# Attention: score products split into two 64-row halves of the array, issued between the two halves of the search; one bank per search product

## The chip, the cores and the metric

The program runs on one core of one Trainium2 chip (trn2). The metric is the time of one execution in microseconds (us) on the device. The kernel before takes 1336.98 us, the median of three runs (1336.76 to 1342.62).

## The reference

Two transformer layers over one sequence of 2048 tokens of width 128: a recurrent memory layer with an eight-expert feed-forward layer, then an attention layer with a ternary feed-forward layer as its gate. The change touches only the attention, in essence this:

```
q, k, v = x @ Wq.T + bq, x @ Wk.T + bk, x @ Wv.T + bv      # 2048 x 128
# the reshape makes 16 "heads" of 2048 positions x 8 numbers each
att = softmax(einsum('nqd,nkd->nqk', q, k))                 # 16 x 2048 x 2048
out = einsum('nqk,nkd->nqd', att + batch_pos, v)
```

So each head has a 2048 x 2048 table of scores, each a dot product of only 8 numbers, and a softmax over each row of it.

## The kernel before, in words

Matmuls run in bf16 here, and precision is kept by parts: each fp32 number of q and k is written as a sum of three bf16 numbers, and the nine pairs of parts (`PAIRS`) are laid one under the other. A head's queries (tile `qb`) and keys (tile `kb`) so have 9 x 8 = 72 rows (`ROWS`) of 2048 columns. Three more rows (`KR` = 75) subtract each query's maximum: the queries' rows 72 to 74 hold minus the maximum in three parts, the keys' rows hold ones. A second copy of the first eight pairs lies in rows 64 to 127 of the "twin" tiles `qs` and `ks`, so that a matmul that needs 64 rows can use either half of the 128-row array.

A head takes two passes. The **search** finds each query's largest score roughly, from eight of the nine pairs (64 rows): `search` (lines 1572 to 1578) issues two matmuls, one in the lower half of the array (`kb`, `qb`, rows 0 to 63), one in the upper half (`ks`, `qs`, rows 64 to 127), for 128 queries by 2 x 512 keys, into two neighbouring PSUM banks. VectorE (DVE) then takes the maximum over 1024 numbers (`largest`, L1696). A head has 32 such steps. The **score pass** computes 64 units of 128 keys by 512 queries with all 75 rows (`scores`, L1587, one matmul over the full array), ScalarE (ACT) takes the exponential (L1679) into `prob`, and four units at a time are multiplied with the values (`values`, L1627, four fp32 matmuls side by side in 32-column strips, adding up over a half head in the last bank).

PSUM has eight banks: `MR` = 2 search pairs take four, `ER` = 3 score units take three, the output has one (`OB`).

The order on TensorE (PE) is written out by hand (lines 1631 to 1657). In step s of head j stand: one search pair (for the head that comes next or after next, `item`), two score units, `ER` units ahead of ACT, and in every odd step one `values`. Twice a head an output half is turned (L1593, four fp32 transposes), once the maxima (L1582). Each instruction waits on counting semaphores for the bank that it writes: a search pair for DVE, a score unit for ACT. DVE's own extra work in a head is the sums (L1708), the reciprocal (L1713), the output (L1717), the final maximum (`nmx`, L1699) and the copy of the turned maxima (`nmT`, L1702); GpSimd (POOL) splits the maxima into three parts (L1766 to L1775), and SyncE (SP), whose queue issues all DMAs, brings them into `qb` (`load_maxima`, L1544, L1546) and loads the head after next (`load_head`, L1422). Four heads stand in one turn of a loop (`NTURN` = 4 turns). Ahead of the loop PE and DVE make the first 12 search steps of head 1 (`AHEAD`). Banks are taken round, so where the number of units of a turn isn't a multiple of `ER`, `score_slot_before` names the last unit of the turn that used the bank.

Of the kernel before, what the change touches and what calls it, by code (L numbers as in the profile page):

```python
# [28 lines left out]
DH = 8  # L29
# [5 lines left out]
KR = ROWS + 3  # L35
HPT = 4
TWIN = 64
ROW_LOADS = [16 * 2 * len(PAIRS), 16 * 2 * (TWIN // DH)]
# [130 lines left out]
def memory_and_ffn_phase(nc, whole, ctx, sb, sem, ps, c, w, keep, state, nlast, d):  # L169
# [234 lines left out]
    def _(sp):  # L404
# [55 lines left out]
        sp.dma_start(keep["ones_row"].rearrange("j (c t) -> (j c) t", c=NC), one[:]).then_inc(zero_stored, 16)  # L460
# [15 lines left out]
        sp.wait_ge(zero_stored, 48)  # L476
# [4 lines left out]
        for j in range(2):  # L481
            sp.dma_start(keep["kb"][j][ROWS:KR, :], keep["ones_row"]).then_inc(ones_placed, 16)
# [11 lines left out]
        sp.wait_ge(ones_placed, 32)  # L494
# [937 lines left out]
def attention_phase(nc, ctx, sb, sem, ps, c, keep):  # L1432
# [7 lines left out]
    ER = 3  # L1440
    MR = 2
    EB, OB = 2 * MR, 2 * MR + ER
# [27 lines left out]
    def slots_of(j):  # L1470

        names = []
        for s in SR:
            names.append(f"mx{j}.{s}")
            names += [f"mT{j}"] if s == TURN else []
            names += [f"oT{j}{half}" for half in range(2) if s == OUT[half]]
        return names
# [20 lines left out]
    def pe_names(j):  # L1498
        names = []
        for s in SR:  # L1500
            names.append(f"mx{j}.{s}")
            names += [f"st{j}.{2*s+ER+n}" for n in range(2)]
            if s % 2:
                names.append(f"av{j}.{s//2}")
            names += [f"mT{j}"] if s == TURN else []
            names += [f"oT{j}{half}" for half in range(2) if s == OUT[half]]
        return names

    def dve_names(j):
        names = []  # L1510
        for s in SR:
            names.append(f"mx{j}.{s}")
# [29 lines left out]
    def load_maxima(sp, j, count):  # L1542

        sp.dma_start(keep["max_row"].rearrange("j (c t) -> c j t", c=NC), nms[:]).then_inc(max_stored, 16)  # L1544
        sp.wait_ge(max_stored, count)
        sp.dma_start(qb[j][ROWS:KR, :], keep["max_row"]).then_inc(max_loaded[j], 16)  # L1546

    @block.sync
    def _(sp):
        for j in range(2, HPT):  # L1550
            sp.dma_start(kb[j][ROWS:KR, :], keep["ones_row"]).then_inc(ones_placed, 16)
# [12 lines left out]
        for j in JR:  # L1564
            sp.wait_ge(max_loaded[j], 16 * NTURN + (16 if j == 0 else 0))
            sp.wait_ge(qk_loaded[j], HEAD_LOADS * (NTURN + (1 if j < 2 else 0)))

    @block.tensor
    def _(pe):
        mm = nc.tensor.matmul  # L1570

        def search(buf, t, bank):

            f, pair = divmod(t, 2)
            mm(ps[:, bank, :], qb[buf][0:TWIN, f * P:(f + 1) * P],  # L1575
               kb[buf][0:TWIN, pair * 1024:pair * 1024 + 512], start=True, stop=True)
            return mm(ps[:, bank + 1, :], qs[buf][TWIN:P, f * P:(f + 1) * P],  # L1577
                      ks[buf][TWIN:P, pair * 1024 + 512:(pair + 1) * 1024], start=True, stop=True)
# [5 lines left out]
        def scores(j, u):  # L1584
# [13 lines left out]
        for t in range(AHEAD):  # L1598
            if t >= MR:
                pe.wait_ge(first["dve"], 2 + t - MR + 1)  # L1600
            search(1, t, 2 * (t % MR)).then_inc(first["pe"], 1)
        pe.wait_ge(max_loaded[0], 16)
        for u in range(ER):
            ins = scores(0, u)
        ins.then_inc(first["pe"], 1)
        pe.wait_ge(ones_placed, 16 * (HPT - 2))
        pe.wait_ge(first["pe"], 1 + AHEAD + 1)
        pe.sem_inc(pe_s.sem, pe_s.credit())

        with pe.Fori(0, NTURN) as m:  # L1610
            for j in JR:
                def slot_free(name):

                    k = slot_names.index(name) - MR
                    pe.wait_ge(dve_s.sem, (dve_s.now if k >= 0 else dve_s.before)(freed_by(slot_names[k]), m))
# [15 lines left out]
                for s in SR:  # L1631
# [4 lines left out]
                    slot_free(f"mx{j}.{s}")  # L1636
                    search(h % HPT, t, 2 * slot(f"mx{j}.{s}")).then_inc(*pe_s.ends(f"mx{j}.{s}"))
                    for n in (2 * s + ER, 2 * s + ER + 1):
                        hn, un = (j + n // NU) % HPT, n % NU
                        if n == NU:  # L1640

                            hold(pe, held, max_loaded[(j + 1) % HPT], m * 16 + 16 * (1 + (j + 1) // HPT))
                        hb, ub = score_slot_before(hn, un)
                        pe.wait_ge(act_s.sem, act_s.now(f"e{hb}.{ub}", m))
                        scores(hn, un).then_inc(*pe_s.ends(f"st{j}.{n}"))
# [3 lines left out]
                    if s == TURN:  # L1649
                        slot_free(f"mT{j}")  # L1650
                        pe.wait_ge(dve_s.sem, dve_s.now(f"nmx{j}", m))
                        turn_maxima(2 * slot(f"mT{j}")).then_inc(*pe_s.ends(f"mT{j}"))
                    for half in range(2):
                        if s == OUT[half]:
                            slot_free(f"oT{j}{half}")
                            pe.wait_ge(act_s.sem, act_s.now(f"oc{j}{half}", m))
                            turn_output(half, 2 * slot(f"oT{j}{half}")).then_inc(*pe_s.ends(f"oT{j}{half}"))

        pe.wait_ge(last["act"], 1)
        pe.wait_ge(dve_s.sem, dve_s.now(f"mx{HPT-1}.{NS-1}", NTURN - 1))  # L1660
        turn_output(1, 0).then_inc(last["pe"], 1)
# [28 lines left out]
    def _(dve):  # L1690
        v = nc.vector

        def largest(h, t, bank):
# [29 lines left out]
        for t in range(AHEAD):  # L1723
            dve.wait_ge(first["pe"], 1 + t + 1)
            largest(1, t, 2 * (t % MR)).then_inc(first["dve"], 1)
        dve.wait_ge(first["dve"], 2 + AHEAD)
        dve.sem_inc(dve_s.sem, dve_s.credit())

        with dve.Fori(0, NTURN) as m:
            for j in JR:  # L1730
                for s in SR:
                    h, t = item(j, s)
                    dve.wait_ge(pe_s.sem, pe_s.now(f"mx{j}.{s}", m))
                    largest(h, t, 2 * slot(f"mx{j}.{s}")).then_inc(*dve_s.ends(f"mx{j}.{s}"))
                    if s == LAST:
                        dve.wait_ge(dve_s.sem, dve_s.now(f"mx{j}.{s}", m))
                        minus_largest(j + 1, 2).then_inc(*dve_s.ends(f"nmx{j}"))
                    if s == TURN:
# [16 lines left out]
        sums(1, 0).then_inc(last["dve"], 1)  # L1755
# [6 lines left out]
    def _(pool):  # L1762
# [25 lines left out]
        with pool.Fori(0, NTURN) as m:  # L1788
            for j in JR:
# [4 lines left out]
                hold(pool, held, max_loaded[j], m * 16 + 16)  # L1794
# [192 lines left out]
def build(nc, d, out):  # L1987
    with ExitStack() as whole:
        def allocators(ctx, prefix=""):
# [11 lines left out]
                    ones_row=nc.dram_tensor("ones_row", (3, T), BF16).ap(),  # L2001
# [56 lines left out]
```

## Time and profile before

| | |
|---|---|
| median of three runs | 1336.98 us |
| profiled execution, its own time | 1345.73 us |
| its span, first to last instruction | 1343.9 us |
| busy: PE, DVE, ACT, POOL (share of the span) | 87%, 70%, 53%, 11% |
| granted TensorE clock, mean | 0.914 |
| search reductions, L1696 | 524 of 1221 ns |
| exponentials, L1679 | 1024 of 605 ns |

The span has three parts: the memory layer and both feed-forward layers up to about 490 us, the attention from about 492 to 1277 us, and the output projection. Times in a timeline row are in us from the span's start; a matmul's duration there covers its way through the array too, so the pace of matmuls is read from their starts. A row that merges several ("x2") begins with the first and lasts to the end of the last.

### The profile page before, as it was taken

The page shows a single profiled execution, that of the slowest core. Times are in us where ns is not written, and L with a number is a line of the kernel's source. Part 1 is how long each engine was busy: PE and PEld are TensorE (multiplying, and loading weights), DVE is VectorE, ACT ScalarE, POOL GpSimd, SP SyncE. Part 2 cuts the span into 40 slices and gives each one's busy share as a digit, 9 for nine tenths or more (in the row PEclk, how much of TensorE's full clock was granted, in tenths as well). Part 3 has the DMA queues.
Part 4 walks back from the last instruction along what each step waited for, and adds up shares of the span by engine and source line. Part 5 has one row for each costly group of instructions (what it writes and reads, how often), then busy time and mean ns, then how long its engine had stood idle before and what let it go on. Part 6 is the DMA issues. An engine that isn't in the chain of part 4 may idle for free. (4 is left out here: it accounts for less than half of the span.)

```text
span 1343.9 us, 22583 instructions
## 1 busy us (share of the span) xinstructions
PE 1171.0 (87%) x6812; PEld 530.1 (39%) x6812; DVE 938.1 (70%) x1335; ACT 714.2 (53%) x1338; POOL 146.1 (11%) x254
## 2 busy tenths in 40 slices
PE   4899998997767669999989999989999989999943
PEld 2887887885545342222212222212222222222232
DVE  3633545464566757888868888868888868888845
ACT  1334353432113106777766777757777767777600
POOL 3221221311102010000000000000000000000042
PEclk7899998997767868999989999989999989999966
DMA  4030103040541614314311412420441231243101
GB/s 118 3 101 1 33 19 55 1 58 1 69 60 32 81 10 34 27 16 30 35 23 14 35 20 17 34 36 2 34 34 15 23 36 15 22 34 29 39 4 31
DMA packets 183515, 42.98 MB, mean 32 GB/s; under 512 B 167296, under 2 KB 180640, under 8 KB 183407
## 3 DMA queue, kind: packets, MB, share of 16 engines
q1 hardware_dynamic: 183406, 41.56, 25.1%
q8 instruction: 65, 1.06, 0.4%
q14 instruction: 44, 0.35, 0.1%
HBM read 34.57 MB, written 6.95 MB: 31 GB/s over the span
## 5 line engine op out<-in xcount | busy, mean ns | idle before, releaser
L1696 DVE TENSOR_REDUCE mxp<-ps 128x1 f32<-128x1024 f32 x524 | 623.4, 1221 | 131.8 <-PE ps L1577 131.6
L1679 ACT ACTIVATE prob<-ps 128x512 f32<-128x512 f32 x1024 | 532.8, 605 | 180.1 <-PE ps L1587 180.1
L1587 PE MATMUL ps<-qb,kb 75*128 75x512 bf16 x1027 | 321.9, 390 | 15.1 <-ACT prob L1679 11.6
L1627 PE MATMUL ps<-prob,vh 128*32 128x512 f32 x2048 | 276.1, 612 | 0.0
L1575 PE MATMUL ps<-kb,qb 64*128 64x512 bf16 x524 | 207.0, 395 | 23.9 <-DVE mxp L1696 16.0
L1577 PE MATMUL ps<-ks,qs 64*128 64x512 bf16 x524 | 207.0, 395 | 0.0
L1575 PEld LDWEIGHTS ps<-kb,qb 64*128 64x128 bf16 x524 | 48.5, 93 | 339.1 <-issue 248.5
L1587 PEld LDWEIGHTS ps<-qb,kb 75*128 75x128 bf16 x1027 | 76.3, 97 | 171.0 <-ACT prob L1679 84.6
L1188 ACT COPY lv<-ps 128x512 f32<-128x512 f32 (+1 forms) x96 | 52.6, 550 | 77.1 <-PE ps L595 77.0
L1766 POOL CAST nms<-nmT 16x128 bf16<-16x128 f32 x17 | 4.8, 283 | 720.2 <-DVE nmT L1702 720.2
L931 DVE TENSOR_TENSOR xs<-ps,xs 128x512 f32<-128x512 f32 x48 | 32.9, 685 | 63.2 <-PE ps L595 63.2
L1083 DVE TENSOR_REDUCE mxp<-ps 128x1 f32<-128x1024 f32 x32 | 39.1, 1223 | 41.9 <-PE ps L779 41.9
L1627 PEld LDWEIGHTS ps<-prob,vh 128*32 128x32 f32 x2048 | 40.5, 108 | 66.1 <-issue 66.1
L595 PE MATMUL ps<-xs,lv 128*128 128x128 f32 x384 | 60.9, 288 | 1.3 <-DVE xs L931 1.3
L595 PEld LDWEIGHTS ps<-xs,lv 128*128 128x128 f32 x384 | 53.0, 202 | 2.6 <-DVE xs L931 1.5
L583 PE MATMUL ps<-lv 128*128 128x128 f32 x320 | 50.5, 280 | 0.0
L1577 PEld LDWEIGHTS ps<-ks,qs 64*128 64x128 bf16 x524 | 48.5, 93 | 0.0
L583 PEld LDWEIGHTS ps<-lv 128*128 128x128 f32 x320 | 42.3, 191 | 3.6 <-issue 2.7
L1245 ACT ACTIVATE gT<-ps 128x512 f32<-128x512 f32 x16 | 9.6, 597 | 57.0 <-PE ps L734 57.0
L779 PE MATMUL ps<-kb,qb 72*128 72x512 bf16 x64 | 24.7, 477 | 16.8 <-DVE mxp L1083 16.8
L586 PE MATMUL ps<-lv 128*128 128x128 f32 x256 | 39.0, 275 | 0.0
L586 PEld LDWEIGHTS ps<-lv 128*128 128x128 f32 x256 | 33.7, 192 | 0.0
(271 smaller groups left out, 1157.0 us busy)
## 6 DMA issues: line engine op xcount, KB each, us to landing
qb<-qk_parts SPq DMA_DIRECT2D x162, 32.0 KB
kb<-qk_parts SPq DMA_DIRECT2D x162, 32.0 KB
toeplitz<-rel_table SPq DMA_DIRECT2D x16, 320.0 KB, 6.0
qs<-qk_parts SPq DMA_DIRECT2D x144, 32.0 KB
ks<-qk_parts SPq DMA_DIRECT2D x144, 32.0 KB
qk_parts<-qkparts SPq DMA_DIRECT2D x16, 192.0 KB, 3.0
w1e<-in_ffn_w SPq DMA_DIRECT2D x8, 176.0 KB, 2.8
w3e<-in_ffn_w SPq DMA_DIRECT2D x8, 176.0 KB, 2.8
```

The source lines that it names most:

```text
L583: mm(out[:, s * P:(s + 1) * P], NTr[s], N[s], start=True, stop=True)
L586: mm(out[:, (2 + s) * P:(3 + s) * P], N[s], NTr[s], start=True, stop=True)
L595: ins = mm(half(SOL, i)[:, s * P:(s + 1) * P], N[s], xin, start=True, stop=True)
L931: v.tensor_tensor(xs[:, both(pair), (k + 1) % 2].rearrange("p i s a d -> p i (s a d)"), SOL[:].rearrange("p (i n) -> p i n", i=2), xin, AL ...
L1083: v.tensor_reduce(keep["mxp"][:, 0, f, pair:pair + 1], PEAK.rearrange("p a t -> p (a t)"), AX.X, ALU.max).then_inc(*dve_m.ends(f"pk{n}"))
L1188: nc.scalar.copy(lv[:, i % 2, (k + 1) % 2, 0:width].rearrange("p a t -> p (a t)"), POWER[i % 2][:, 0:width * P]).then_inc(*act_m.ends(f"lv ...
L1575: mm(ps[:, bank, :], qb[buf][0:TWIN, f * P:(f + 1) * P], kb[buf][0:TWIN, pair * 1024:pair * 1024 + 512], start=True, stop=True)
L1577: return mm(ps[:, bank + 1, :], qs[buf][TWIN:P, f * P:(f + 1) * P], ks[buf][TWIN:P, pair * 1024 + 512:(pair + 1) * 1024], start=True, stop ...
L1587: return mm(ps[:, EB + (j * NU + u) % ER, :], kb[j][0:KR, kt * P:(kt + 1) * P], qb[j][0:KR, q0:q0 + 512], start=True, stop=True)
L1627: ins = mm(ps[32 * n:32 * n + VW, OB, :], vh[:, j, kt, :], prob[:, v % RING, n, :], start=(v % HV == 0), stop=(v % HV == HV - 1))
L1679: nc.scalar.activation(prob[:, u // QUAD % RING, u % QUAD, :], ps[:, EB + (j * NU + u) % ER, :], ACT.Exp).then_inc(*act_s.ends(f"e{j}.{u}"))
L1696: return v.tensor_reduce(mxp[:, h % 2, f, pair:pair + 1], ps[:, bank:bank + 2, :].rearrange("p a t -> p (a t)"), AX.X, ALU.max)
```

## The change

Each score unit's 75 rows are split in two products that add up in the unit's bank: the "main" product over 64 rows (eight pairs), and the "rest" over the ninth pair, the three maximum rows and 22 rows of zeros (33 rows, `PR` = 97 rows in all). Even units run in the upper half of the array (main from `ks`, `qs`; rest from `kb`, `qb` rows 64 to 96), odd units in the lower half (main from `kb`, `qb`; rest from `ks`, `qs` rows 0 to 32). In a step the order is: first search product (lower), main of the even unit (upper), main of the odd unit (lower), rest of the even (upper), rest of the odd (lower), second search product (upper). The twin tiles get the ninth pair, maxima, ones and zeros too: two more row loads for each head, one more load of the maxima, three more small loads of ones and zeros for each head buffer.

Each search product now has a bank and a reduction over 512 numbers of its own. Score units get four banks (`ER` = 4, so they run four ahead), the search three single banks (`MR` = 3), the output one.

```diff
-ROW_LOADS = [16 * 2 * len(PAIRS), 16 * 2 * (TWIN // DH)]
+PR = 64 + 33
+ROW_LOADS = [16 * 2 * len(PAIRS), 16 * 2 * (TWIN // DH + 1)]
...
         for j in range(2):
-            sp.dma_start(keep["kb"][j][ROWS:KR, :], keep["ones_row"]).then_inc(ones_placed, 16)
+            sp.dma_start(keep["kb"][j][ROWS:PR, :], keep["ones_row"]).then_inc(ones_placed, 16)
+            sp.dma_start(keep["qb"][j][KR:PR, :], keep["ones_row"][KR - ROWS:]).then_inc(ones_placed, 16)
+            sp.dma_start(keep["ks"][j][ROWS - TWIN:PR - TWIN, :], keep["ones_row"]).then_inc(ones_placed, 16)
+            sp.dma_start(keep["qs"][j][KR - TWIN:PR - TWIN, :], keep["ones_row"][KR - ROWS:]).then_inc(ones_placed, 16)
...
-    for r, pair in enumerate(PAIRS[:TWIN // DH] if twin else PAIRS):
-        row = TWIN * twin + r * DH
+    for r, pair in enumerate(PAIRS):
+        row = (TWIN + r * DH) % P if twin else r * DH
...
-    ER = 3
-    MR = 2
-    EB, OB = 2 * MR, 2 * MR + ER
+    ER = 4
+    MR = 3
+    EB, SB, OB = 0, ER, ER + MR
...
         sp.dma_start(qb[j][ROWS:KR, :], keep["max_row"]).then_inc(max_loaded[j], 16)
+        sp.dma_start(qs[j][ROWS - TWIN:KR - TWIN, :], keep["max_row"]).then_inc(max_loaded[j], 16)
...
-        def search(buf, t, bank):
+        def search(buf, t, twin, bank):
 
             f, pair = divmod(t, 2)
-            mm(ps[:, bank, :], qb[buf][0:TWIN, f * P:(f + 1) * P],
-               kb[buf][0:TWIN, pair * 1024:pair * 1024 + 512], start=True, stop=True)
-            return mm(ps[:, bank + 1, :], qs[buf][TWIN:P, f * P:(f + 1) * P],
-                      ks[buf][TWIN:P, pair * 1024 + 512:(pair + 1) * 1024], start=True, stop=True)
+            k0 = pair * 1024 + twin * 512
+            rows = slice(TWIN, P) if twin else slice(0, TWIN)
+            queries, keys = (qs, ks) if twin else (qb, kb)
+            return mm(ps[:, bank, :], queries[buf][rows, f * P:(f + 1) * P], keys[buf][rows, k0:k0 + 512], start=True, stop=True)
...
-            return mm(ps[:, EB + (j * NU + u) % ER, :], kb[j][0:KR, kt * P:(kt + 1) * P], qb[j][0:KR, q0:q0 + 512],
-                      start=True, stop=True)
+            return ps[:, EB + (j * NU + u) % ER, :], slice(kt * P, (kt + 1) * P), slice(q0, q0 + 512)
+
+        def scores_main(j, u):
+            out, keys, queries = score_slot(j, u)
+            if u % 2:
+                return mm(out, kb[j][0:TWIN, keys], qb[j][0:TWIN, queries], start=True, stop=False)
+            return mm(out, ks[j][TWIN:P, keys], qs[j][TWIN:P, queries], start=True, stop=False)
+
+        def scores_rest(j, u):
+            out, keys, queries = score_slot(j, u)
+            if u % 2:
+                return mm(out, ks[j][0:PR - TWIN, keys], qs[j][0:PR - TWIN, queries], start=False, stop=True)
+            return mm(out, kb[j][TWIN:PR, keys], qb[j][TWIN:PR, queries], start=False, stop=True)
...
-                    slot_free(f"mx{j}.{s}")
-                    search(h % HPT, t, 2 * slot(f"mx{j}.{s}")).then_inc(*pe_s.ends(f"mx{j}.{s}"))
+                    slot_free(f"ma{j}.{s}")
+                    search(h % HPT, t, 0, slot(f"ma{j}.{s}")).then_inc(*pe_s.ends(f"ma{j}.{s}"))
...
+                    scores_main(h0, u0)
...
+                    scores_main(h1, u1)
+                    scores_rest(h0, u0).then_inc(*pe_s.ends(f"st{j}.{2*s+ER}"))
+                    scores_rest(h1, u1).then_inc(*pe_s.ends(f"st{j}.{2*s+ER+1}"))
+                    slot_free(f"mb{j}.{s}")
+                    search(h % HPT, t, 1, slot(f"mb{j}.{s}")).then_inc(*pe_s.ends(f"mb{j}.{s}"))
...
-            return v.tensor_reduce(mxp[:, h % 2, f, pair:pair + 1], ps[:, bank:bank + 2, :].rearrange("p a t -> p (a t)"), AX.X, ALU.max)
+            k = 2 * pair + twin
+            return v.tensor_reduce(mxp[:, h % 2, f, k:k + 1], ps[:, bank, :], AX.X, ALU.max)
```

On PE, two neighbouring steps inside a head before, an even one and an odd one with its `values`. In a row stand the line, the operation, out<-in with the tiles' names, and what it waits for (`dve_b`: DVE's counter, `act_b`: ACT's):

```order
L1615 REGISTER_ALU
L1575 MATMUL ps<-kb,qb 128x512 [waits dve_b]
L1577 MATMUL ps<-ks,qs 128x512
L1644 REGISTER_ALU
L1587 MATMUL ps<-qb,kb 128x512 [waits act_b]
L1644 REGISTER_ALU
L1587 MATMUL ps<-qb,kb 128x512 [waits act_b]
L1627 MATMUL ps<-prob,vh 32x512 x4
```

The same place in the changed program, an odd step (an even one reads the same without its last row):

```order
L1638 REGISTER_ALU
L1587 MATMUL ps<-kb,qb 128x512 [waits dve_b]
L1666 REGISTER_ALU
L1602 MATMUL ps<-qs,ks 128x512 [waits act_b]
L1669 REGISTER_ALU
L1601 MATMUL ps<-qb,kb 128x512 [waits act_b]
L1608 MATMUL ps<-qb,kb 128x512
L1607 MATMUL ps<-qs,ks 128x512
L1638 REGISTER_ALU
L1587 MATMUL ps<-ks,qs 128x512 [waits dve_b]
L1650 MATMUL ps<-prob,vh 32x512 x4
```

The second search product (L1577 before) has moved behind the scores and waits for a bank of its own; each full-array score matmul has become two half-array ones, so a step has six matmuls in place of four.

## Rows read from the trace of the kernel before

**Rows 1.** The page: engines' busy time, and the costliest group with the idle before it.

```profile
PE 1171.0 (87%) x6812; PEld 530.1 (39%) x6812; DVE 938.1 (70%) x1335; ACT 714.2 (53%) x1338; POOL 146.1 (11%) x254
...
L1696 DVE TENSOR_REDUCE mxp<-ps 128x1 f32<-128x1024 f32 x524 | 623.4, 1221 | 131.8 <-PE ps L1577 131.6
```

**Rows 2.** Busy time in one head: length, PE, PEld, DVE, ACT, POOL, clock, DMA share, GB/s.

```profile
636.52:682.70 46.18, 45.24 (x267) 11.39 (x265) 39.40 (x43) 34.23 (x66) 1.68 (x5) 1.00 0.24 26
```

**Rows 3.** Timeline of two steps: start, duration, engine, line, out<-in, count [idle before].

```profile
803.02 0.39 PE L1575 MATMUL ps<-kb,qb 64*128 64x512 bf16 x1
...
803.34 0.11 PEld L1587 LDWEIGHTS ps<-qb,kb 75*128 75x128 bf16 x2 [0.23 <-issue]
803.34 0.61 PE L1587 MATMUL ps<-qb,kb 75*128 75x512 bf16 x2
803.45 1.23 DVE L1696 TENSOR_REDUCE mxp<-ps 128x1 f32<-128x1024 f32 x1 [0.52 <-PE ps L1577]
803.77 2.06 ACT L1679 ACTIVATE prob<-ps 128x512 f32<-128x512 f32 x4 [0.77 <-PE ps L1587]
...
803.88 0.39 PE L1575 MATMUL ps<-kb,qb 64*128 64x512 bf16 x1
...
804.74 1.07 PE L1627 MATMUL ps<-prob,vh 128*32 128x512 f32 x8
805.74 0.09 PEld L1575 LDWEIGHTS ps<-kb,qb 64*128 64x128 bf16 x1 [0.84 <-issue]
```

**Rows 4.** Timeline ahead of the loop, clock 0.5: two search pairs without a wait.

```profile
493.27 0.60 PE L1575 MATMUL ps<-kb,qb 64*128 64x512 bf16 x1
...
493.28 0.11 PEld L1575 LDWEIGHTS ps<-kb,qb 64*128 64x128 bf16 x1
...
493.67 0.63 PE L1575 MATMUL ps<-kb,qb 64*128 64x512 bf16 x1
...
493.92 13.67 DVE L1696 TENSOR_REDUCE mxp<-ps 128x1 f32<-128x1024 f32 x12 [0.27 <-PE ps L1577]
```

**Rows 5.** Timeline: reductions in a row; sums; a search pair that waits for DVE.

```profile
791.36 2.36 DVE L1696 TENSOR_REDUCE mxp<-ps 128x1 f32<-128x1024 f32 x2 [0.36 <-PE ps L1577]
...
799.88 1.23 DVE L1696 TENSOR_REDUCE mxp<-ps 128x1 f32<-128x1024 f32 x1 [0.73 <-PE ps L1577]
...
801.02 0.36 DVE L1708 TENSOR_REDUCE osum<-ps 128x36 f32<-128x72 f32 x2
...
801.17 0.39 PE L1575 MATMUL ps<-kb,qb 64*128 64x512 bf16 x1 [0.35 <-DVE mxp L1696]
```

**Rows 6.** Groups of DVE with shapes kept apart: count, busy us, mean ns.

```profile
L931 DVE TENSOR_TENSOR xs<-ps,xs 128x512 f32<-128x512 f32 x48 | 32.9, 685 | 63.2 <-PE ps L595 63.2
...
L1708 DVE TENSOR_REDUCE osum<-ps 128x36 f32<-128x72 f32 x66 | 12.0, 224 | 2.8 <-PE ps L1593 2.8
```

**Rows 7.** Timeline: DVE's other work in a head.

```profile
779.74 0.20 DVE L1713 RECIPROCAL rec<-osum 128x8 f32<-128x8 f32 x1
...
781.37 0.21 DVE L1717 TENSOR_TENSOR att_all<-osum,rec 128x64 f32 x1
...
782.93 0.28 DVE L1702 COPY nmT<-ps 16x128 f32<-16x128 f32 x1 [0.21 <-PE ps L1582]
```

**Rows 8.** Timeline: the last two score units of a loop turn.

```profile
693.31 0.39 PE L1587 MATMUL ps<-qb,kb 75*128 75x512 bf16 x1
...
694.39 0.39 PE L1587 MATMUL ps<-qb,kb 75*128 75x512 bf16 x1 [0.69 <-ACT prob L1679]
```

**Rows 9.** Timeline of SP's queue: memory layer's end; a head's last load, its maxima.

```profile
377.19 3.10 SPq L441 DMA_DIRECT2D toeplitz<-rel_table  x4
431.00 2.32 SPq L421 DMA_DIRECT2D qk_parts<-qkparts  x4
...
764.87 0.35 SPq L1422 DMA_DIRECT2D ks<-qk_parts  x1
785.33 0.32 SPq L1544 DMA_DIRECT2D max_row<-nms  x1
```

More of the change, by code:

```diff
@@ L1500, in pe_names @@
         for s in SR:
-            names.append(f"mx{j}.{s}")
-            names += [f"st{j}.{2*s+ER+n}" for n in range(2)]
+            names += [f"ma{j}.{s}"] + [f"st{j}.{2*s+ER+n}" for n in range(2)] + [f"mb{j}.{s}"]
             if s % 2:
@@ L1597, in _ @@
         turn_maxima(OB).then_inc(first["pe"], 1)
[L1598 to L1602, printed above, removed]
+        for u in range(2 * AHEAD):
+            if u >= MR:
+                pe.wait_ge(first["dve"], 2 + u - MR + 1)
+            search(1, u // 2, u % 2, SB + u % MR).then_inc(first["pe"], 1)
+        pe.wait_ge(max_loaded[0], 32)
+        pe.wait_ge(ones_placed, 64 * (HPT - 2))
         for u in range(ER):
-            ins = scores(0, u)
+            scores_main(0, u)
+            ins = scores_rest(0, u)
         ins.then_inc(first["pe"], 1)
-        pe.wait_ge(ones_placed, 16 * (HPT - 2))
-        pe.wait_ge(first["pe"], 1 + AHEAD + 1)
+        pe.wait_ge(first["pe"], 1 + 2 * AHEAD + 1)
         pe.sem_inc(pe_s.sem, pe_s.credit())
@@ L1651, in _ @@
                         pe.wait_ge(dve_s.sem, dve_s.now(f"nmx{j}", m))
-                        turn_maxima(2 * slot(f"mT{j}")).then_inc(*pe_s.ends(f"mT{j}"))
+                        turn_maxima(slot(f"mT{j}")).then_inc(*pe_s.ends(f"mT{j}"))
                     for half in range(2):
@@ L1656, in _ @@
                             pe.wait_ge(act_s.sem, act_s.now(f"oc{j}{half}", m))
-                            turn_output(half, 2 * slot(f"oT{j}{half}")).then_inc(*pe_s.ends(f"oT{j}{half}"))
+                            turn_output(half, slot(f"oT{j}{half}")).then_inc(*pe_s.ends(f"oT{j}{half}"))
         pe.wait_ge(last["act"], 1)
-        pe.wait_ge(dve_s.sem, dve_s.now(f"mx{HPT-1}.{NS-1}", NTURN - 1))
-        turn_output(1, 0).then_inc(last["pe"], 1)
+        pe.wait_ge(dve_s.sem, dve_s.now(f"mb{HPT-1}.{NS-1}", NTURN - 1))
+        turn_output(1, SB).then_inc(last["pe"], 1)
     @block.scalar
@@ L1722, in _ @@
         copy_turned(OB).then_inc(first["dve"], 1)
[L1723 to L1726, printed above, removed]
+        for u in range(2 * AHEAD):
+            dve.wait_ge(first["pe"], 1 + u + 1)
+            largest(1, u // 2, u % 2, SB + u % MR).then_inc(first["dve"], 1)
+        dve.wait_ge(first["dve"], 2 + 2 * AHEAD)
         dve.sem_inc(dve_s.sem, dve_s.credit())
@@ L1732, in _ @@
                     h, t = item(j, s)
-                    dve.wait_ge(pe_s.sem, pe_s.now(f"mx{j}.{s}", m))
-                    largest(h, t, 2 * slot(f"mx{j}.{s}")).then_inc(*dve_s.ends(f"mx{j}.{s}"))
+                    for twin, name in enumerate((f"ma{j}.{s}", f"mb{j}.{s}")):
+                        dve.wait_ge(pe_s.sem, pe_s.now(name, m))
+                        largest(h, t, twin, slot(name)).then_inc(*dve_s.ends(name))
                     if s == LAST:
-                        dve.wait_ge(dve_s.sem, dve_s.now(f"mx{j}.{s}", m))
-                        minus_largest(j + 1, 2).then_inc(*dve_s.ends(f"nmx{j}"))
+                        dve.wait_ge(dve_s.sem, dve_s.now(f"mb{j}.{s}", m))
+                        minus_largest(j + 1, QB).then_inc(*dve_s.ends(f"nmx{j}"))
                     if s == TURN:
@@ L1741, in _ @@
                         dve.wait_ge(pool_s.sem, at(pool_s, "m1", m, j - 1))
-                        copy_turned(2 * slot(f"mT{j}")).then_inc(*dve_s.ends(f"nmT{j}"))
+                        copy_turned(slot(f"mT{j}")).then_inc(*dve_s.ends(f"nmT{j}"))
                     for half in range(2):
@@ L1745, in _ @@
                             dve.wait_ge(pe_s.sem, pe_s.now(f"oT{j}{half}", m))
-                            sums(half, 2 * slot(f"oT{j}{half}")).then_inc(*dve_s.ends(f"sum{j}{half}"))
+                            sums(half, slot(f"oT{j}{half}")).then_inc(*dve_s.ends(f"sum{j}{half}"))
                         if s == OUT[half] + 1:
@@ L1754, in _ @@
         dve.wait_ge(last["pe"], 1)
-        sums(1, 0).then_inc(last["dve"], 1)
+        sums(1, SB).then_inc(last["dve"], 1)
         dve.wait_ge(last["dve"], 1)
```

49 lines of the change are left out of this document (28 added, 21 removed).

## The prediction

> **What bounds the kernel now.** I read four views, in this order. The page first: PE is busy for 87% of the span, DVE for 70%, and the search reduction L1696 is DVE's largest group, 524 of 1221 ns, with 131.6 us of idle ahead of it in which it waits for PE [rows 1]. A share of the span doesn't say which engine sets the pace, so next the busy times of one head well inside the loop, from POOL's work on the maxima of one head to the same of the next: 46.18 us, of which PE is busy 45.24, DVE 39.40, ACT 34.23, at full granted clock (2.4 GHz) [rows 2]. Then the timeline of two steps, the smallest stretch that repeats. From search pair to search pair over two steps it is 805.74 - 803.02 = 2.72 us, and PE waits for nobody in it: the gaps ahead of its weight loads are put down to "issue", not to an engine. It divides into search to scores 803.34 - 803.02 = 0.32; scores to the next search 803.88 - 803.34 = 0.54; the second step the same 0.32 + 0.54 (values start at 804.74); values to the next search 1.00 [rows 3].
>
> Inside that, what is streaming and what is changing over? Two scores in a row lie 0.61 - 0.39 = 0.22 us apart, although each needs new weights: the two weight loads together take only 0.11, so the second runs under the first matmul [rows 3]. So a 512-column matmul costs a slot of 0.22. Then search to scores (0.32) is one slot, since both halves stream at once, plus 0.10, and scores to search (0.54) is two slots plus 0.10. The 0.10 appears wherever PE goes between 64-row halves, the full array and 32-column strips. Five such changes in two steps cost 0.5 of 2.72 us.
>
> DVE in the same two steps: two reductions. When the next one is ready, they follow each other by 2.36 - 1.23 = 1.13 us [rows 5], so DVE needs 2.27 of 2.72 us. ACT needs 2.06 for four exponentials [rows 3]. PE is the bound, DVE next with 0.45 to spare.
>
> **The change, part by part.**
>
> *PE.* A step has six half-array products, three in each half. If the halves run side by side, a step is three slots, 0.66, with no change of mode in it; before it was 0.32 + 0.54 = 0.86. Two steps and values: 1.32 + 0.10 + 1.00 = 2.42 us. The same number comes from taking away three of the five changes from 2.72 (2.42). That pairs of halves follow without a change-over is seen once, ahead of the loop: at half clock the second pair starts 0.40 after the first, about one slot of 512 columns at 1.2 GHz, and its weight load starts 0.01 after the first matmul [rows 4]. No row has half-array products that add up in one bank; I bound the slot by 0.22 [rows 3] below, and above by a slot plus one weight load that isn't hidden, 0.11 for two in rows 3, some 0.09 for one.
>
> *DVE.* Two reductions over 512 replace one over 1024. No row has that shape from PSUM. Two points: 72 numbers, 0.22 long and 0.36 - 0.22 = 0.14 apart; 1024 numbers, 1.22 long and 1.13 apart [rows 5, 6]. On the line between them 512 numbers are 0.14 + 440 x 0.99/952 = 0.60 apart and 0.68 long; a PSUM operation on 512 numbers has 0.685 [rows 6]. Four in two steps need 2.40 us, against 2.27 before. So DVE and PE come out almost equal (2.40 and 2.42), and the banks between them decide.
>
> *Three single search banks.* Call the two steps' search products a0, b0, a1, b1, at PE times 0, 0.44, 0.66, 1.10. A reduction starts 0.43 after its matmul's start (803.45 - 803.02 [rows 3]), and PE starts 0.06 after the end of the reduction that it waits for (801.17 against 799.88 + 1.23 [rows 5]). DVE: a0 from 0.43 to 1.11, then every 0.60. b1 needs the bank of a0, so it starts at 1.17 and not 1.10. Its own slot 0.22, change 0.10, values 1.00: the next a0 is at 2.49, its reduction can start at 2.92, and DVE is free at 0.43 + 2.40 = 2.83. So neither engine is full, and the two steps take **2.49 us**: 0.23 less. There are 16 heads of 16 such pairs of steps: 256 x 0.23 = **-58.9 us**.
>
> *What a head has besides.* 46.18 - 16 x 2.72 = 2.66 us now, from the turned outputs and maxima on PE and from waits for DVE and ACT around them. DVE's part is 2 x (0.36 + 0.20 + 0.21) for sums, reciprocal and output, 0.28 for the maxima's copy and a small reduction like the reciprocal's, 2.0 in all [rows 5, 7]. DVE now idles 46.18 - 39.40 = 6.78 us per head [rows 2], which hides them; afterwards it has 16 x 0.09 = 1.4. Late next is b1, queued on PE ahead of values, whose completion ACT's copy of the output waits for. At worst all 2.0 go on the path, at best none, since PE is away with its transposes at the same time. I take the middle, 1.0: 16 x 1.0 = **+16 us**, ends 0 and 32.
>
> *Turn ends.* At the end of each of the four turns the last score unit waits 694.39 - 693.31 = 1.08 instead of 0.22 [rows 8], because 256 units don't divide by three banks and the bank asked for is the one used just before. With four banks they do: 4 x 0.86 = **-3.4 us**.
>
> *Ahead of the loop.* 12 reductions took 13.67 us [rows 4]; 24 of 0.60 take 14.4: **+0.7 us**.
>
> *DMAs.* A head has two more row loads, 0.35 of SP's queue each, and one more maxima load. After a head's last load SP idles from 765.2 to 785.3 [rows 9], so they cost nothing; without that cover it would be some 1 us a head. In the memory layer six more small loads and four row loads stand ahead of SP's next wait, which lasts from 380.3 to 431.0 [rows 9]: nothing, and at most about 5 us if a toeplitz load behind them were due at once.
>
> Sum: -58.9 + 16 - 3.4 + 0.7 = -45.6. The profiled execution took 1345.73 us, so it would take 1300.1; it is 8.75 above the median of the runs, and by the median the forecast is 1336.98 - 45.6 = **1291 us**. Its own range: with extras of 0 it is 1275, with 32 it is 1307, and some 4 us for the slot and the reduction's pace on either side: 1271 to 1311.
>
> **Rivals.**
>
> *Weight loads in a half don't hide (slower).* A half then pays its 0.09 for each of its three products: 6 x 0.09 = 0.54 more in two steps, 2.96 instead of 2.42, against 2.72 now: 256 x 0.24 - 3.4 + 0.7 = +59, **1396 us**. It turns slower from 0.05 per product on. For it: the new order puts three products on the same half one behind the other, and no warm row shows that. Against it: both the score pair at full clock and the two search pairs at half clock load under a matmul on the same rows [rows 3, 4].
> The Trainium skill, "TensorE: Matmul & The Clock Gate", Part 3, says that a weight load overlaps with matmuls in flight only when its row group differs; by that rule this rival would come about. The trace disagrees: the second score's load uses the same 75 rows as the matmul under way, and both loads end within 0.11 [rows 3].
>
> *DVE sets the pace (slower).* If reductions of 512 don't follow each other at 0.60 but each waits for its own product, at 0.685 + 0.06 each, four are 2.98 in two steps, and all of DVE's other work is on the path: 256 x 0.26 + 32 - 3.4 = +95, **1432 us**. It decides from 2.72 / 4 = 0.68 each. Against it: where the next was ready, the long ones overlapped by 0.09 [rows 5], and by the times above only one of four has to wait for its product.
>
> *Half hidden (a smaller gain).* Slots of 0.25 to 0.26 make PE 2.60 to 2.66 for two steps: 15 to 31 us less where the sum has 59, extras at 8 to 16: **1312 to 1335 us**.
>
> *Both better.* If b1's wait is absorbed (2.42) and the extras stay at 2.66, it is 256 x 0.30 + 3.4 = 80 less: **1257 us**. It would need DVE's other work to cost nothing with 0.09 of slack.
>
> **How the numbers follow.** The forecast 0.70, both better 0.04, half hidden 0.12 (of it 0.02 within 0.5% of before), loads not hidden 0.08, DVE 0.06. Half a per cent, 6.7 us, is about what a measurement of this kernel can tell from no change. Faster by more: 0.70 + 0.04 + 0.10 = 0.84; within: 0.02; slower: 0.08 + 0.06 = 0.14. The range reaches from the forecast's low end to the half-hidden case as far as it is clearly faster, 1270 to 1330, which leaves out 0.04 + 0.02 + 0.14 = 0.20.
>
> **What would show it.** Right: the two-step period at 2.45 to 2.55, the six half products of a step starting in pairs 0.22 apart, the reductions 0.68 long and 0.60 apart with a short wait for PE once in two steps, no 0.69 wait at a turn's end, and a head of 43 to 44 us. Wrong: products of one half 0.3 or more apart with loads standing between them (weight loads); DVE without idle time while PE waits for its banks all the time (DVE); a head's extra beyond 16 periods far above 4.7 us, or SP's loads as releasers of PE.

## The result, and the profile after

The changed kernel takes 1296.89 us, the median of four runs (1291.89 to 1301.11); the kernel before, on the same chip, 1336.87 (1335.71 to 1342.62). The ratio is 0.969, with a 95% interval of 0.965 to 0.974: faster, inside the predicted range, 5.5 us above the predicted 1291. The profiled execution took 1297.69 us against 1345.73, 48.0 less.

Where it went: the first `values` product of the loop starts at 512.02 us before and 510.50 after, the last at 1274.47 and 1225.89. The loop so lasts 715.4 us where it lasted 762.4: 47 us, the whole difference but one.

The page of the kernel after, engines' busy time and costliest group, as in [rows 1]:

```profile
PE 1127.3 (87%) x7841; PEld 566.0 (44%) x7841; DVE 968.2 (75%) x1859; ACT 714.0 (55%) x1338; POOL 146.4 (11%) x254
...
L1726 DVE TENSOR_REDUCE mxp<-ps 128x1 f32<-128x512 f32 x1048 | 657.7, 683 | 61.3 <-PE ps L1587 56.8
```

PE's share stayed at 87% although it issues 1029 more matmuls. The reductions are twice as many and 683 ns each, and DVE's wait for PE ahead of them fell from 131.6 to 56.8 us.

Busy time in one head after (length; PE, PEld, DVE, ACT, POOL; clock, DMA share, GB/s), as in [rows 2]:

```profile
627.95:671.42 43.47, 42.27 (x331) 13.79 (x330) 41.25 (x74) 34.23 (x66) 1.69 (x5) 1.00 0.36 30
```

A head is 2.71 us shorter (43.47 for 46.18), and 16 x 2.71 = 43.4. At each turn's end the interval between `values` products that took 3.58 us before takes 2.49, so 1.09 - 0.23 = 0.86 goes there beyond the shorter period, and 4 x 0.86 = 3.4. PE and DVE are now almost level, with 1.20 and 2.22 us idle.

The timeline of two steps after (start, duration, engine, line, out<-in, count [idle before]), for [rows 3]:

```profile
630.33 0.39 PE L1587 MATMUL ps<-kb,qb 64*128 64x512 bf16 x1
630.33 0.39 PE L1602 MATMUL ps<-qs,ks 64*128 64x512 bf16 x1
630.34 0.10 PEld L1601 LDWEIGHTS ps<-qb,kb 64*128 64x128 bf16 x1
...
630.55 0.38 PE L1601 MATMUL ps<-qb,kb 64*128 64x512 bf16 x1
...
630.55 0.38 PE L1608 MATMUL ps<-qb,kb 33*128 33x512 bf16 x1
...
630.77 0.38 PE L1607 MATMUL ps<-qs,ks 33*128 33x512 bf16 x1
630.77 0.38 PE L1587 MATMUL ps<-ks,qs 64*128 64x512 bf16 x1
...
631.42 0.38 PE L1607 MATMUL ps<-qs,ks 33*128 33x512 bf16 x1
631.49 0.09 PEld L1587 LDWEIGHTS ps<-ks,qs 64*128 64x128 bf16 x1 [0.20 <-DVE mxp L1726]
631.50 0.39 PE L1587 MATMUL ps<-ks,qs 64*128 64x512 bf16 x1
...
631.81 1.06 PE L1650 MATMUL ps<-prob,vh 128*32 128x512 f32 x8
...
632.81 0.09 PEld L1587 LDWEIGHTS ps<-kb,qb 64*128 64x128 bf16 x1 [0.84 <-DVE mxp L1726]
```

Three pairs of halves in a step, 0.22 apart, and from search to search over two steps 632.81 - 630.33 = 2.48 us (2.49 in most places of a head). The only wait is that of the last search product for DVE, 0.08 behind its neighbour in the other half.

### The profile page after: what moved, and what is told of

It is laid out like the page before. It is cut to its first block and busy times, and to the rows that moved or that the text cites. A ratio compares the mean times of both kernels' runs of the same rounds, so it can differ in the third digit from the quotient of the medians.

```text
span 1295.9 us, 26288 instructions
## 1 busy us (share of the span) xinstructions
PE 1127.3 (87%) x7841; PEld 566.0 (44%) x7841; DVE 968.2 (75%) x1859; ACT 714.0 (55%) x1338; POOL 146.4 (11%) x254
## 5 line engine op out<-in xcount | busy, mean ns | idle before, releaser
L1726 DVE TENSOR_REDUCE mxp<-ps 128x1 f32<-128x512 f32 x1048 | 657.7, 683 | 61.3 <-PE ps L1587 56.8
L1602 PE MATMUL ps<-qs,ks 64*128 64x512 bf16 x514 | 199.3, 388 | 14.1 <-ACT prob L1708 14.1
L1601 PE MATMUL ps<-qb,kb 64*128 64x512 bf16 x514 | 196.3, 382 | 2.9
L1608 PE MATMUL ps<-qb,kb 33*128 33x512 bf16 x514 | 197.4, 384 | 0.0
L1607 PE MATMUL ps<-qs,ks 33*128 33x512 bf16 x514 | 196.9, 383 | 0.0
L1607 PEld LDWEIGHTS ps<-qs,ks 33*128 33x128 bf16 x514 | 48.5, 94 | 50.6 <-issue 1.1
L1089 DVE TENSOR_REDUCE mxp<-ps 128x1 f32<-128x1024 f32 x32 | 39.1, 1223 | 41.9 <-PE ps L785 41.9
L1602 PEld LDWEIGHTS ps<-qs,ks 64*128 64x128 bf16 x514 | 47.7, 93 | 30.6 <-ACT prob L1708 30.3
L1601 PEld LDWEIGHTS ps<-qb,kb 64*128 64x128 bf16 x514 | 48.5, 94 | 22.5 <-ACT prob L1708 14.2
L589 PE MATMUL ps<-lv 128*128 128x128 f32 x320 | 50.5, 280 | 0.0
```

What stands on the lines that cost most here:

```text
L589: mm(out[:, s * P:(s + 1) * P], NTr[s], N[s], start=True, stop=True)
L1089: v.tensor_reduce(keep["mxp"][:, 0, f, pair:pair + 1], PEAK.rearrange("p a t -> p (a t)"), AX.X, ALU.max).then_inc(*dve_m.ends(f"pk{n}"))
L1601: return mm(out, kb[j][0:TWIN, keys], qb[j][0:TWIN, queries], start=True, stop=False)
L1602: return mm(out, ks[j][TWIN:P, keys], qs[j][TWIN:P, queries], start=True, stop=False)
L1607: return mm(out, ks[j][0:PR - TWIN, keys], qs[j][0:PR - TWIN, queries], start=False, stop=True)
L1608: return mm(out, kb[j][TWIN:PR, keys], qb[j][TWIN:PR, queries], start=False, stop=True)
```

## The experiments

Theory 1 is the prediction's: PE's slots and changes of mode set the period of two steps, DVE is just behind, and the halves only pay together with the banks. The rivals were that one part of the change carries all of it, and that DVE already sets the pace. The head's time below goes from POOL's first work on the maxima of a head to that of the next, in the profiled execution of each kernel. A measured total without an interval is that of a single execution; the total of the kernel before beside it is a median of seven.

**The banks alone.** One search bank each and four score banks, but scores again as one 75-row product over the full array, and both search products at the start of a step:

```diff
+                    slot_free(f"mb{j}.{s}")
+                    search(h % HPT, t, 1, slot(f"mb{j}.{s}")).then_inc(*pe_s.ends(f"mb{j}.{s}"))
...
-                    scores_main(h0, u0)
+                    scores(h0, u0).then_inc(*pe_s.ends(f"st{j}.{2*s+ER}"))
...
-                    scores_main(h1, u1)
-                    scores_rest(h0, u0).then_inc(*pe_s.ends(f"st{j}.{2*s+ER}"))
-                    scores_rest(h1, u1).then_inc(*pe_s.ends(f"st{j}.{2*s+ER+1}"))
-                    slot_free(f"mb{j}.{s}")
-                    search(h % HPT, t, 1, slot(f"mb{j}.{s}")).then_inc(*pe_s.ends(f"mb{j}.{s}"))
+                    scores(h1, u1).then_inc(*pe_s.ends(f"st{j}.{2*s+ER+1}"))
```

> Four score banks, three single search banks and reductions over 512 as in the changed kernel, but the scores in one full-array matmul of 75 rows, and both search products together at the step's start as before. Theory 1 (the gain is PE's changes of mode that the split takes away; the banks serve it): two steps take 2.72 us at least, the sum of before, and up to 3.0 if the second product of a search pair has to wait for a bank with DVE 0.6 a reduction; profiled time 1340 to 1410 us. Rival (the gain is the banks: more score units ahead and a finer grain between PE and DVE): two steps about 2.5 us and about 1300 us.

Measured: 1402.8 us, 60 more than the kernel before on the same chip (1342.76); a head takes 50.45. Timeline of two steps:

```profile
622.96 0.39 PE L1587 MATMUL ps<-kb,qb 64*128 64x512 bf16 x1
623.27 0.09 PEld L1587 LDWEIGHTS ps<-ks,qs 64*128 64x128 bf16 x1 [0.22 <-DVE mxp L1715]
623.27 0.39 PE L1587 MATMUL ps<-ks,qs 64*128 64x512 bf16 x1
...
625.98 0.09 PEld L1587 LDWEIGHTS ps<-kb,qb 64*128 64x128 bf16 x1 [0.42 <-issue]
```

In this step the second search product waits for its bank and starts 0.31 after the first, no longer beside it. Two steps are 625.98 - 622.96 = 3.02, just above the 3.0 that was expected at most, so single banks cost 0.30 against the 2.72 of before. They are no gain by themselves.

**The split alone.** Scores in halves and staggered, but `ER` = 3, the search in two pairs of banks and one reduction over 1024:

```diff
-    ER = 4
-    MR = 3
-    EB, SB, OB = 0, ER, ER + MR
+    ER = 3
+    MR = 2
+    EB, SB, OB = 2 * MR, 0, 2 * MR + ER
...
-            return v.tensor_reduce(mxp[:, h % 2, f, k:k + 1], ps[:, bank, :], AX.X, ALU.max)
+            return v.tensor_reduce(mxp[:, h % 2, f, pair:pair + 1], ps[:, bank:bank + 2, :].rearrange("p a t -> p (a t)"), AX.X, ALU.max)
```

> The split products in the changed order, but with the banks of before: three for scores, two pairs for the search, one reduction over 1024. At a turn's last step the two score units stand one after the other, since the second waits for the first's exponential there. Theory 1 with the banks as its condition: PE alone would need 2.42 us for two steps, but a search pair's two banks are now held from the step's first product to its last, so PE waits for DVE: 2.6 to 2.85 us, profiled time 1330 to 1390 us, the wait standing ahead of the first search product. Rival (the split alone gives the gain): 2.42 to 2.5 us and 1285 to 1300 us.

Measured: 1388.47 us; a head takes 49.31. PE in the timeline of its second step:

```profile
620.57 0.38 PE L1587 MATMUL ps<-kb,qb 64*128 64x512 bf16 x1
620.58 0.37 PE L1602 MATMUL ps<-qs,ks 64*128 64x512 bf16 x1
621.21 0.39 PE L1601 MATMUL ps<-qb,kb 64*128 64x512 bf16 x1 [0.26 <-ACT prob L1711]
...
624.04 0.39 PE L1601 MATMUL ps<-qb,kb 64*128 64x512 bf16 x1 [0.26 <-ACT prob L1711]
```

Two steps are 624.04 - 621.21 = 2.83, within what was expected, but for another reason: the wait stands at the second score product and is for ACT, which has only three score banks to work ahead in. The expectation had put it at the search and at DVE. So each part alone loses (50.45 and 49.31 a head against 46.18) and the two together gain 2.71: the split shortens PE's work, and only with the new banks can PE use it. Whether four score banks would do without the single search banks, no run tried.

**Half the reduction.** `largest` reads 256 of the 512 columns:

```diff
-            return v.tensor_reduce(mxp[:, h % 2, f, k:k + 1], ps[:, bank, :], AX.X, ALU.max)
+            return v.tensor_reduce(mxp[:, h % 2, f, k:k + 1], ps[:, bank, 0:256], AX.X, ALU.max)
```

> The changed kernel with each search reduction over 256 of its 512 columns, so the maximum is taken over half of the keys only; all else is left. A reduction is then about 0.42 us long and 0.33 apart. Theory 1 (PE's own 2.42 us plus 0.07 for the second search product of the odd step, which waits for DVE): two steps take 2.42 us. Rival (half-array slots are longer than 0.22 and DVE plays no part): 2.49 stays. For what a head has beyond 16 such periods (3.63 us in the changed kernel): as predicted (DVE's other work without slack) it falls to 2.7 or less, with both intervals at the output about 3.1; if it is ACT's copy of the output instead, the interval of 3.30 us at each half's end stays 3.2 to 3.4, and only the 3.29 at the maxima shrinks. Profiled time 1275 to 1283 us by theory 1.

Measured: 1278.6 us. Busy time in one head:

```profile
620.62:663.10 42.48, 41.34 (x331) 12.16 (x330) 26.35 (x74) 34.23 (x66) 1.69 (x6) 1.00 0.36 30
```

DVE is now busy for 26.35 of 42.48 us, and yet the head is only 0.99 shorter. Two steps take 2.41, the prediction's sum for PE alone (2.42): the reductions cost the kernel after 0.08 in two steps. What is left in a head beyond 16 periods, 42.48 - 16 x 2.41 = 3.9, did not shrink. The prediction had put the growth of these extras, from 2.66 to 3.66, down to DVE's other work; with DVE idle for 16 us in a head, that cause falls.

Where are they then? In the kernel after, the starts of `values` inside a head lie 2.49 apart (one of them 2.52) but for five places. Two of these intervals are 3.30 (ACT's copy of an output half), two 3.10 (the turning of an output half: four transposes of 0.66 together), one 3.29 (the turning of the maxima): 2 x 0.81 + 2 x 0.61 + 0.80 = 3.64, all of 43.47 - 16 x 2.49 = 3.63. The first of them, in a timeline of the kernel after:

```profile
639.27 1.06 PE L1650 MATMUL ps<-prob,vh 128*32 128x512 f32 x8
...
640.41 0.59 ACT L1696 COPY oq<-ps 128x512 f32<-128x512 f32 x1 [0.89 <-PE ps L1650]
...
641.55 0.39 PE L1602 MATMUL ps<-qs,ks 64*128 64x512 bf16 x1 [0.24 <-ACT prob L1708]
```

ACT has nothing else to do than wait for these `values` (0.89), because the copy stands in its queue ahead of exponentials that are ready; then PE waits for ACT's banks. And the turned maxima:

```profile
627.04 0.28 PE L1591 MATMUL ps<-ident,nmx 128*16 128x128 f32 x1
627.51 0.27 DVE L1732 COPY nmT<-ps 16x128 f32<-16x128 f32 x1
...
627.84 0.39 PE L1587 MATMUL ps<-kb,qb 64*128 64x512 bf16 x1 [0.52 <-DVE nmT L1732]
```

The next search product waits for the bank into which the maxima were just turned. The two places left empty to come round to three banks ("skip" in the list of banks) both stand behind the turned maxima, so that product asks for the same bank.

**The copy two units later.** ACT copies each output half two score units later:

```diff
-    FETCH = (NU // 2 + 1, 1)
+    FETCH = (NU // 2 + 3, 3)
```

> The changed kernel with ACT's copy of the output half two exponentials later (after unit 35 and unit 3 in place of 33 and 1), nothing else. If the 3.30 us interval at each half's end is ACT standing at that copy until the last values product is done, the exponentials of the next two units run in that time: the interval falls to 2.5 us, a head from 43.47 to about 41.9, and the time by 16 x 1.6 = 26 us, to about 1271 us (ratio to before 0.95). If it is DVE's other work, as the prediction had it, nothing changes: 43.4 to 43.5 us a head and 1297 us.

Measured: 1270.72 us (1267.39 to 1274.64), ratio to before 0.946 (0.942 to 0.949). Timeline around the copy:

```profile
636.80 1.07 PE L1650 MATMUL ps<-prob,vh 128*32 128x512 f32 x8
...
637.93 0.58 ACT L1696 COPY oq<-ps 128x512 f32<-128x512 f32 x1
...
639.29 1.06 PE L1650 MATMUL ps<-prob,vh 128*32 128x512 f32 x8
```

The copy waits for nobody, and the interval is 2.49 like the others. A head falls from 43.47 to 41.86, by 2 x 0.81: this part of the extras was ACT standing in its own queue.

**The same in the kernel before.** The same line of the kernel before, nothing else:

> The kernel before with ACT's copy of the output two units later, nothing else. There the interval with the copy is 3.08 us against 2.72, so at most 2 x 0.36 us of a head is to be had: a head of 45.5 to 45.9 us instead of 46.18, 5 to 11 us in all. If the copy cost as much there as in the changed kernel (0.81 each), a head would fall to 44.6.

Measured: 1332.4 us, where the unchanged kernel took 1343.77 on the same chip, and a head of 45.85, against 46.18. Of the 11 us between the totals, 16 x 0.33 = 5 are the heads'. What the copy costs in the kernel before is more than the 0.33. First the unmoved copy there, then the moved one:

```profile
795.37 1.06 PE L1627 MATMUL ps<-prob,vh 128*32 128x512 f32 x8
...
796.50 0.58 ACT L1667 COPY oq<-ps 128x512 f32<-128x512 f32 x1 [0.53 <-PE ps L1627]
...
798.45 1.07 PE L1627 MATMUL ps<-prob,vh 128*32 128x512 f32 x8
```

```profile
641.92 1.06 PE L1627 MATMUL ps<-prob,vh 128*32 128x512 f32 x8 [0.16 <-ACT oq L1667]
```

Unmoved, the interval is 798.45 - 795.37 = 3.08 against 2.72, so two copies cost 0.72 a head. Moved, the intervals are 2.95 and 2.87, as the next `values` must now wait for the bank that the copy reads: the later copy gives back 0.33 of the 0.72. In the kernel after it gives back 1.61 of 1.62. So from before to after the copy's cost in a head went from 0.72 to 1.62. Before, ACT was busy for 2.06 of 2.72 us [rows 3]; after, for 2.06 of 2.49, so it has less idle time in which to make a stall good. That this alone makes the difference is an argument; no run tried it by itself.

**Copy later, and another bank for the maxima.** As well as the later copy, one empty place moves ahead of the turned maxima:

```diff
-            names += [f"mT{j}", f"skip{j}a", f"skip{j}b"] if s == TURN else []
+            names += [f"skip{j}a", f"mT{j}", f"skip{j}b"] if s == TURN else []
```

> The changed kernel with ACT's copy two units later (as in e4) and the two unused places in the search banks' round put one ahead of and one behind the turned maxima, instead of both behind: the search product after the transposed maxima then takes a bank that has long been free, not the one that DVE has just to copy out. In e4 the interval there is 3.29 us and PE waits in it for DVE's copy of the maxima. Expected: 2.8 us there (2.49 and the transpose), a head 41.3 us instead of 41.85, 16 x 0.5 = 8 us less than e4, about 1263 us. Rival (DVE's own work there is on the path, whichever bank is taken): 3.2 to 3.3 stays and 1271 us.

Measured: 1265.82 us (1262.23 to 1269.84), ratio to before 0.942 (0.938 to 0.946). Timeline at the maxima, and busy time in one head:

```profile
625.66 0.27 PE L1591 MATMUL ps<-ident,nmx 128*16 128x128 f32 x1
...
625.86 0.39 PE L1587 MATMUL ps<-kb,qb 64*128 64x512 bf16 x1
```

```profile
626.50:667.86 41.36, 41.34 (x332) 13.93 (x330) 41.07 (x75) 34.10 (x66) 1.70 (x6) 1.00 0.37 31
```

The search product follows the transpose at once, without a wait. The head loses another 0.50 and is filled: PE is busy for 41.34 of 41.36 us, DVE for 41.07. This is the fastest kernel here, some 31 us under the kernel after (measured on different chips; the heads give 16 x 2.11 = 34) and 6% under the kernel before; by medians it is 5 us under the one with the later copy alone, but the intervals of their ratios overlap, so this last step rests on the head (41.86 to 41.36), not on the total.

**Products grouped by half.** In a step both products of the lower half first, then both of the upper:

```diff
...
-                    hb, ub = score_slot_before(h0, u0)
-                    pe.wait_ge(act_s.sem, act_s.now(f"e{hb}.{ub}", m))
-                    scores_main(h0, u0)
                     hb, ub = score_slot_before(h1, u1)
                     pe.wait_ge(act_s.sem, act_s.now(f"e{hb}.{ub}", m))
                     scores_main(h1, u1)
-                    scores_rest(h0, u0).then_inc(*pe_s.ends(f"st{j}.{2*s+ER}"))
                     scores_rest(h1, u1).then_inc(*pe_s.ends(f"st{j}.{2*s+ER+1}"))
+                    hb, ub = score_slot_before(h0, u0)
+                    pe.wait_ge(act_s.sem, act_s.now(f"e{hb}.{ub}", m))
+                    scores_main(h0, u0)
+                    scores_rest(h0, u0).then_inc(*pe_s.ends(f"st{j}.{2*s+ER}"))
```

> The changed kernel with the six products of a step grouped by half instead of alternating: search (lower), main and rest of the odd unit (lower), then main and rest of the even unit (upper), search (upper). Same matmuls, same banks. If PE starts matmuls strictly in the order of its queue, a product for a free half stands behind one that waits for the other half: the upper half starts at 0.44 us of the step, a step takes 4 slots or more instead of 3, two steps 2.9 to 3.1 us, a head 52 to 53 us, about 1450 us. Rival (PE takes a product of a free half past one that waits, so only the tiles matter, not the order): 2.49 us and about 1300 us.

Measured: 1310.74 us, far from the 1450 of the theory that PE takes its products in program order. Two steps take 2.49 as in the kernel after. PE's timeline, first a step without a wait, then the next one:

```profile
642.04 0.39 PE L1587 MATMUL ps<-kb,qb 64*128 64x512 bf16 x1
642.05 0.39 PE L1602 MATMUL ps<-qs,ks 64*128 64x512 bf16 x1
642.26 0.38 PE L1601 MATMUL ps<-qb,kb 64*128 64x512 bf16 x1
642.27 0.38 PE L1608 MATMUL ps<-qb,kb 33*128 33x512 bf16 x1
642.48 0.38 PE L1607 MATMUL ps<-qs,ks 33*128 33x512 bf16 x1
...
643.80 0.39 PE L1601 MATMUL ps<-qb,kb 64*128 64x512 bf16 x1 [0.73 <-ACT prob L1708]
643.89 0.38 PE L1602 MATMUL ps<-qs,ks 64*128 64x512 bf16 x1
```

In the program L1601 and L1607 (lower half) stand ahead of L1602 and L1608 (upper half); in the trace L1602 starts with the search product, 0.21 ahead of L1601. A product of a free half starts ahead of products that wait for the other half. The stagger written out in the change is thus not what makes the halves run side by side.
The Trainium skill, "TensorE: Matmul & The Clock Gate", Part 3, says that matmuls start and end strictly in program order; these rows show starts out of it.
The grouping still costs 0.8 us a head (44.27 against 43.47). In the second step L1601 waits 0.73 for ACT, and L1602, whose bank ACT clears one exponential earlier, starts only behind it. That PE takes a product past a busy half but not past one that waits for a semaphore is what I conclude from this place; no run tried it by itself.

**A rest of 11 rows.** The rest without its 22 rows of zeros, so that it sits on a 32-row tile of the array:

```diff
-                return mm(out, ks[j][0:PR - TWIN, keys], qs[j][0:PR - TWIN, queries], start=False, stop=True)
-            return mm(out, kb[j][TWIN:PR, keys], qb[j][TWIN:PR, queries], start=False, stop=True)
+                return mm(out, ks[j][0:KR - TWIN, keys], qs[j][0:KR - TWIN, queries], start=False, stop=True)
+            return mm(out, kb[j][TWIN:KR, keys], qb[j][TWIN:KR, queries], start=False, stop=True)
```

> The changed kernel with the rest products over their 11 rows alone, without the 22 rows of zeros: they then run on 32-row tiles, so a step changes the array's mode twice (64 to 32 rows and back). Each change is 0.1 us plus the halves' waiting for each other. Theory (the gain is the changes of mode that are gone): four changes more in two steps, 2.9 to 3.0 us, a head about 52 us, 1420 to 1440 us. Rival (what counts is only that two products run side by side; the number of rows doesn't matter): 2.49 us, about 1300 us.

Measured: 1495.44 us. PE in a step:

```profile
639.95 0.38 PE L1601 MATMUL ps<-qb,kb 64*128 64x512 bf16 x1
640.25 0.39 PE L1608 MATMUL ps<-qb,kb 11*128 11x512 bf16 x1
640.26 0.39 PE L1607 MATMUL ps<-qs,ks 11*128 11x512 bf16 x1
640.57 0.39 PE L1587 MATMUL ps<-ks,qs 64*128 64x512 bf16 x1
```

Each change between 64-row and 32-row tiles adds 0.08 to 0.10 to a slot of 0.22 (640.25 - 639.95 = 0.30, 640.57 - 640.26 = 0.31), much as between halves and the full array [rows 3]. Two steps are 642.75 - 639.72 = 3.03 and a head 52.36, close to what was expected. The four changes are some 0.36 of the 3.03 - 2.41 = 0.62 by which this exceeds PE's own two steps; another 0.22 is a slot, because in these two steps two products, the lower main at 639.95 and the last search product at 641.43, have none beside them in the other half. The zeros, which look like wasted rows, are what keeps a step in one mode and its slots in pairs. The total is some 55 us above what was expected, and the granted clock goes with it (the first head, then a later one):

```profile
491.37:574.52 83.15, 80.77 (x261) 13.42 (x260) 45.63 (x78) 27.99 (x51) 1.83 (x7) 0.50 0.22 24
...
636.80:689.16 52.36, 51.63 (x331) 12.16 (x330) 43.24 (x74) 34.23 (x66) 1.64 (x5) 1.00 0.28 25
```

The first head is granted 0.50 of the full clock (1.2 GHz) throughout and takes 83.15 us; in the kernel after that head has 0.77 and takes 50.46. So it is 24 us longer than the 52.36 - 43.47 = 8.89 of an ordinary head explains. Three later heads, at a clock of 0.78 to 0.82, are 8 to 10 us longer each than the same heads of the kernel after plus 8.89 (62.28, 68.97 and 67.63 against 43.47, 50.63 and 50.49; the last two lie across a turn's end). That is 51 us in all. Why the clock stayed low for longer here, no run shows.

## Why the prediction was right, and where it was not

- **PE's slots and changes, 2.42: right.** Without DVE's share two steps measure 2.41. Pairs follow 0.22 apart, and a change of mode cost about the same again where four were added (0.08 to 0.10 each, rest of 11 rows).
- **Weight loads in a half hide: right.** The load for L1601 starts at 630.34, 0.01 after the search product in the same rows has started, and is done by 630.44, ahead of its slot at 630.55. The rule of the Trainium skill that the prediction weighed here ("TensorE: Matmul & The Clock Gate", Part 3: a load overlaps only with matmuls of another row group) does not hold in these rows; the rival built on it, 1396 us, did not come about.
- **Reductions of 512: right.** 683 ns each, and 24 of them ahead of the loop follow each other at (14.44 - 0.68)/23 = 0.60:

```profile
490.41 14.44 DVE L1726 TENSOR_REDUCE mxp<-ps 128x1 f32<-128x512 f32 x24 [0.26 <-PE ps L1587]
```

- **b1's wait and the period of 2.49: right.** The wait is 0.08 (forecast 0.07), the period 2.49.
- **Extras of a head: the size right, the cause wrong.** The forecast was 2.66 + 1.0 = 3.66, measured 3.63. But the step behind the 1.0 failed: that DVE's sums, reciprocals and outputs lose their cover, so that `values`, and with it ACT's copy, comes late. With a DVE that idles 16 us in a head the intervals with the copy and the transposes are still 3.30 and 3.10. The extras are ACT's copy (1.62), the transposes (1.22) and the turned maxima's bank (0.80); of DVE's work PE waits there only for the copy of the maxima, and that because of the bank that was picked. Two edits took 2.11 of them away. That the size came out is luck. In the kernel before the same places take 3.08, 3.57 and 2.98 us against 2.72, which is 0.72, 1.70 and 0.26 a head. So the copy grew by 0.90 and the maxima by 0.54, the transposes shrank by 0.48, and the sum, +0.96, happens to lie beside the middle of two bounds. The reason would have led an engineer to shorten DVE's small operations, which hold up none of these intervals but the maxima's. The timeline of before had a hint: ACT, at 2.06 of 2.72 us [rows 3], was to lose a third of its slack, and the prediction gave ACT's own waiting no price.
- **Turn ends: right.** The last score units start without a wait (681.93 for L1602, 682.14 for L1601), where [rows 8] has 0.69, and the interval there is 2.49 in place of 3.58.
- **Ahead of the loop: right.** 14.44 us for 14.4.
- **DMAs: right.** The loads end long before SP's next wait, as in [rows 9]; in the memory layer SP waits from 377.0 to 427.4 behind the added ones. SP's queue after, a head's last load and the maxima:

```profile
654.97 1.69 SPq L1428 DMA_DIRECT2D ks<-qk_parts  x1
673.38 0.32 SPq L1549 DMA_DIRECT2D max_row<-nms  x1
...
675.12 0.27 SPq L1552 DMA_DIRECT2D qs<-max_row  x1
```

- **The sum.** For the loop -58.9 + 16 - 3.4 = -46.3, measured -47.0. From one profiled execution to the other the whole is -48.0 against -45.6; by medians it is only -40.0. The 5.5 us that the forecast misses lie in the last step, in carrying the sum over to the median: the profiled execution of before was 8.75 us above its median, that of after 0.8. The first `values` product of the loop starts anywhere from 503.3 to 514.5 us in the ten profiled executions of this study. So the memory layer ahead of the loop, which the change hardly touches, varies by 11 us from one execution to another. It goes roughly with the granted clock: the mean over the first 480 us is 0.91 where the loop starts at 503.3, 0.86 or 0.87 in three executions where it starts at 512.0 to 514.5, and 0.88 to 0.90 in the six others (505.7 to 512.0). Why the clock differs between executions, no run shows.

## What to carry to other kernels

Count changes of the array's mode as you count matmuls: here each costs nearly half a 512-column slot, so zero rows that keep neighbours in one mode are worth more than the rows they waste, but only with the banks that let PE use the time (each part alone was slower than before). When one engine's period shrinks, reprice every wait inside the other engines' queues: ACT's copy went from 0.72 to 1.62 us a head, and one constant took it back. And where a sum comes out right, test its causes all the same: take away the suspected one and see whether the time goes with it.

## What the runs showed of the hardware that was not expected

The two 64-row halves of the array take their products past each other: L1602 starts at 642.05, ahead of L1601 at 642.26, which precedes it in the program. That is the kernel with products grouped by half. A change to 32-row tiles costs 0.08 to 0.10 us, about what one to the full array does. A reduction of 256 numbers from PSUM takes 0.41 to 0.43 us, and where the next is ready it follows 0.33 later; in this row of four the second still waits for its product and follows after 0.47:

```profile
628.23 1.55 DVE L1726 TENSOR_REDUCE mxp<-ps 128x1 f32<-128x256 f32 x4 [0.85 <-PE ps L1587]
```
